# Four graph layers on one core: the exponential moved to the front of ScalarE's tick in the attention-head stage

### Which function is being tuned?

```python
def _L3_gnn_ref(feats, adj_mat, fc_w, fc_b, q_w, q_b, k_w, k_b, fp_w, fp_b):
    feat_proj = (feats @ fc_w + fc_b).reshape(bs, n, HEADS, dim).transpose(0, 2, 1, 3)
    q = feat_proj @ q_w + q_b
    k = feat_proj @ k_w + k_b
    logits = q + jnp.swapaxes(k, -1, -2)
    masked = logits + (1.0 - adj_mat[:, None]) * NEG
    masked = jax.nn.leaky_relu(masked, negative_slope=0.01)
    attn = jax.nn.softmax(masked, axis=-1)
    out = attn @ feat_proj
    out = out.transpose(0, 2, 1, 3).reshape(bs, n, HEADS * dim)
    out = out @ fp_w + fp_b + feats
    return jax.nn.sigmoid(out)
```

### What was edited?

ScalarE's loop issues the exponential of unit t-2 as the first instruction of tick t, ahead of the leaky step of unit t-1, the copy of unit t-5 and the transfer of the values. The other engines' programs are as they were.

```diff
             for t in TICKS:
                 g, h = divmod(t, HEADS)
+                if 0 <= t - 2 < UNITS:
+                    exponent(t - 2)
                 if 0 <= t - 1 < UNITS:
                     leaky(t - 1)
                 if 0 <= t - 5 < UNITS:
                     keep_A(t - 5)
                 if chunk_of(t - 1):
                     keep_V(*chunk_of(t - 1))
                 if h == 7 and 0 <= g + 2 < NG:
                     high_hT(g + 2)
                 if h == 3 and 0 <= g + 1 < NG:
                     high_kq(g + 1)
-                if 0 <= t - 2 < UNITS:
-                    exponent(t - 2)
                 if t in (2, 3):
                     apply_e(2, ((0, 1), (2, 3))[t - 2])
```

### Where does the old version spend its time?

One profiled execution on the slowest core, in us unless ns is written; L12 is line 12 of the kernel. 1 busy time (PEld: TensorE's weight loads), 2 busy tenths in 40 slices (PEclk: granted clock), 3 DMA queues, 4 the chain that ended last, 5 costly groups with the idle time before them and its releaser, 6 DMA issues.

```text
span 953.9 us, 18631 instructions
## 1 busy us (share of the span) xinstructions
PE 876.8 (92%) x5433; PEld 760.7 (80%) x5433; DVE 754.1 (79%) x2717; ACT 779.1 (82%) x1581; POOL 654.2 (69%) x560
## 2 busy tenths in 40 slices
PE   4677689999999999999999977779999999999997
PEld 3666568888888888888888866658888888888886
DVE  4798967666666666666669999988999999999885
ACT  3799787777777777777776647989999999999996
POOL 3387525555555655656556756679999999999896
PEclk9999999999999999999999989999999999999999
DMA  7241000000000000000000012110100111011100
GB/s 211 67 128 39 2 1 1 1 1 1 1 1 1 1 1 1 1 1 2 1 1 1 22 35 73 53 36 16 49 26 26 28 33 43 27 27 28 32 22 23
DMA packets 48138, 25.36 MB, mean 27 GB/s; under 512 B 2851, under 2 KB 47606, under 8 KB 48038
## 3 DMA queue, kind: packets, MB, share of 16 engines
q1 hardware_dynamic: 46768, 23.44, 8.6%
q10 hardware_dynamic: 1078, 0.53, 0.2%
q0 software_dynamic: 192, 0.20, 0.1%
HBM read 18.92 MB, written 4.19 MB: 24 GB/s over the span
## 4 chain that ended last, share of the span: by engine, by line
PE 46%; POOL 26%; DVE 10%; issue 10%; ACT 7%; DMA 1%; SPq 1%; DVEq 0%; POOLq 0%; ACTq 0%
POOL edges L418 13%; PE ps L1105 11%; PE ps L1107 11%; PE ps L1106 11%; PE ps L1158 6%; POOL gT_all L411 6%; POOL edges L411 6%; PE ps L1137 4%; ACT work L787 3%; DVE bn L448 2%; ACT work L833 1%; DVE mv L454 1%; DMA hT_all<-in_L_gnn_fc_w 1%; DVE gT_all L583 1%; ACT hT_all L914 1%
## 5 line engine op out<-in xcount | busy, mean ns | idle before, releaser
L386 POOL TENSOR_TENSOR work<-hT_all,work 128x512 f32<-128x512 f32 x80 | 120.9, 1511 | 174.2 <-ACT work L879 174.2
L1105 PE MATMUL ps<-split,gru_w 128*128 128x512 f32 x480 | 195.2, 407 | 1.4 <-DVE split L596 1.4
L1107 PE MATMUL ps<-split,gru_w 128*128 128x512 f32 x480 | 188.1, 392 | 0.0
L1106 PE MATMUL ps<-split,gru_w 128*128 128x512 f32 x480 | 187.2, 390 | 0.0
L418 POOL TENSOR_TENSOR edges<-edges,small 128x512 f32<-128x512 f32 x128 | 140.0, 1094 | 0.0
L1250 PE MATMUL ps<-hT_all,edges 128*128 128x128 f32 x1024 | 135.8, 276 | 0.0
L390 POOL TENSOR_TENSOR work<-work 128x512 f32<-128x512 f32 x80 | 129.4, 1618 | 6.3
L1250 PEld LDWEIGHTS ps<-hT_all,edges 128*128 128x128 f32 x1024 | 125.6, 192 | 1.0
L619 DVE SCALAR_TENSOR_TENSOR work<-ps,gate_b,work 128x512 f32<-128x512 f32 x80 | 60.1, 751 | 72.1 <-ACT work L871 72.0
L596 DVE TENSOR_TENSOR split<-hT_all,split 128x512 fp32r<-128x512 f32 x80 | 72.5, 907 | 51.2 <-ACT split L854 51.2
L1107 PEld LDWEIGHTS ps<-split,gru_w 128*128 128x128 f32 x480 | 90.1, 188 | 20.6
(11 more groups left out here) (171 smaller groups left out, 2275.1 us busy)
## 6 DMA issues: line engine op xcount, KB each, us to landing
gT_all<-in_adj SPq DMA_DIRECT2D x32, 256.0 KB, 2.9
x_all<-in_x SPq DMA_DIRECT2D x16, 256.0 KB, 3.3
work<-in_adj SPq DMA_DIRECT2D x16, 256.0 KB, 2.7
out_x<-x_all SPq DMA_DIRECT2D x16, 256.0 KB, 2.3
gru_w<-split SPq DMA_DIRECT2D x64, 4.0 KB
gru_w<-gru_w SPq DMA_DIRECT2D x64, 4.0 KB
hT_all<-in_L_gnn_fp_w ACTq DMA_DIRECT2D x1, 512.0 KB, 8.6
hT_all<-in_L_gnn_fc_w SPq DMA_DIRECT2D x1, 512.0 KB, 8.9
```

The source lines that it names most:

```text
L386: pool.tensor_tensor(flat(diff[:, b]), hT_all[:, g], flat(cand_n[:, b]), ALU.subtract).then_inc(c_d, 1)
L1105: pe.matmul(ps[:, bank], hi, split[:, b, src], start=start, stop=False)
L1106: pe.matmul(ps[:, bank], lo, split[:, b, src], start=False, stop=False)
L1107: return pe.matmul(ps[:, bank], hi, split[:, b, src + 1], start=False, stop=stop)
```

### How long did it take before?

| what | value |
|---|---|
| median of 3 runs | 956.06 us |
| the profiled execution's own time | 955.69 us |
| its span | 953.9 us |
| mean granted TensorE clock | 0.991 of full speed |
| TensorE matmuls (PE), busy | 876.8 us, 92% |
| ScalarE (ACT), busy | 779.1 us, 82% |
| VectorE (DVE), busy | 754.1 us, 79% |
| GpSimd (POOL), busy | 654.2 us, 69% |
| line 962, the exponential | 128 times |

### Did it help?

New time over old: 1.019, so slower.

The changed kernel takes 975.28 us (median of 5 runs, 974.38 to 977.21), the kernel before 957.91 us (5 runs, 955.24 to 958.93). The ratio is 1.019, 95% interval 1.0173 to 1.0207: slower by 17.4 us between the medians, clear of the spread of the runs; whether it is more or less than 2% the interval leaves open. The profiled execution took 977.15 us, its span is 975.3 us, and the mean granted clock 0.985.

A forecast was written before the change was run, and what follows sets the result against it. The prediction took TensorE to bound the head stage at 19.69 us a group. ScalarE's ticks sum to 20.1 us, plus 0.5 for late subtractions: 20.6, so 0.9 over 16 groups, 14.5 us more: 970 us, range 963 to 977.

The forecast's parts named there:

- the ring: Head stage: leaky step, GpSimd's subtraction, exponential and next leaky step in sequence take 2.32 us, so plain ticks exceed 2.00.
- TensorE sets the pace before the change: Head stage, 700 to 900 us: TensorE busy 199.78 us of 200, a group takes 19.69 us, ScalarE just able to follow.
- Ticks with more on ScalarE hide the ring: ScalarE, per group: ticks 0 and 2 take 2.77 us, ticks 3, 6 and 7 2.52; only 1, 4, 5 rise to 2.32.
- The subtraction is late behind GpSimd's power and mask steps: GpSimd's queue: power and mask steps make the next subtraction late, estimated at 0.5 us more a group, giving 20.6 us.
- 0.9 us a group over 16 groups: Head stage: 20.6 us a group against 19.69, over 16 groups 14.5 us, about 970 us in all.
- The way to the other side: Head stage: extra operations and TensorE's queue hide the ring, TensorE's rare waits go; about 954 us; faster given 0.04.

### Why was the prediction right?

The main cause is a ring of waits between ScalarE and GpSimd. With the exponential first, the leaky step, GpSimd's subtraction and the exponential of one unit must all lie within one tick of ScalarE. A plain tick (one with ScalarE's four operations only) then takes 2.30 us, where these four take 2.00, and the kernel goes from 957.91 to 975.28 us. Shortening the subtraction alone, from 1.04 to 0.61 us, brings the changed kernel back to 957.0 us; taking as much work from the normalization, which lies outside the ring on the same engine, leaves it at 967.9 us. With the exponential second in the tick and one rounding transfer moved ahead of it the kernel took 956.32 us, although both transfers to TensorE still follow the exponential.

Point by point:

- *TensorE sets the pace before the change, and ScalarE and GpSimd just follow.* Right. With the ring opened and the rounding transfer early, TensorE is busy 200.00 us of 200, and the time comes back to that of before.
- *The ring takes 0.71 + 1.04 + 0.05 + 0.52 = 2.32 us.* Right: 2.30 and 2.32 us in the plain ticks 5 and 1.
- *Ticks with more on ScalarE hide the ring: 2.77, 2.77, and three of 2.52 us.* Right for ticks 0 and 2 (2.77 us each), 3 (2.58) and 6 (2.52). Tick 7 took 2.99 us.
- *The subtraction is late behind GpSimd's power and mask steps, estimated at 0.5 us a group.* The mechanism is there, but this is the term that was too small. The ring and ScalarE's extra work sum to 20.06 us, one whole group took 20.97, so the rest is 0.91 us. Behind the power step, tick 4 takes 2.72 us instead of 2.32, which is 0.40 us. Tick 7 holds 0.47 us: the subtraction starts 0.3 us late behind the mask step and takes 1.42 us instead of 1.04, because VectorE's residual sum L743 runs beside it. The other ticks hold 0.04 us. That slow operation was in the trace of before too, but on the normalization (1.49 us at 805.89 us, beside L743 at 805.71), where nothing waited for it. With half of the normalization, which brings the subtraction forward, ticks 4 and 7 took 2.32 and 2.65 us and a group 20.26 us.
- *0.9 us a group over 16 groups, about 970 us.* The stage lost 1.23 us a group (20.95 against 19.72 us over twelve groups). Tick by tick, ticks 1, 4 and 5 rose by 0.32, 0.63 and 0.28 us and the others by next to nothing: tick 7 took 2.96 us before the change as well, since ScalarE there waited 0.33 us for TensorE. Against the kernel before, its late subtraction only took the place of that wait. It still counts in the changed kernel: with half of the normalization the tick took 2.65 us, and the group was shorter by that as well. From the first leaky step to the last the stage went from 940.3 - 631.5 = 308.8 to 962.5 - 634.0 = 328.5 us, 19.7 us more; the drain behind it is 0.9 us shorter. The traces thus show 18.8 us where the medians differ by 17.4; the 1.4 us between stay open. (The profiled executions as a whole differ by 21.5 us; 2.5 us of that stand ahead of the stage, where nothing was changed.) The time lies inside the range of 963 to 977 us, 5 us above its middle: the change cost 17.4 us and not 14.5, and the kernel before took 957.91 us over five runs, where the forecast started from 956.06.
- *The way to the other side: TensorE spared its rare waits, about 954 us.* It needs the ring open. With the exponential second and the rounding transfer early the waits for the normalized values are gone, and the gain is there but small: ratio 0.9974 (0.9958 to 0.9989), 956.32 against 959.07 us.

What I did not foresee is that an open ring is not enough. With the exponential merely second the kernel took 964.29 us, since once a group VectorE, waiting for the rounding transfer L945, was late for a leaky step by 0.48 us; moving that transfer ahead removed it. And putting the transfers first, with exponential and leaky step behind them, made the kernel slower still, 1004.62 us. By its waits a second ring lay over the first, from the leaky step over GpSimd's normalization and TensorE to ScalarE's copy of the result; no run tested that one by itself.

### What carries over to other kernels?

In a software pipeline whose engines each run a fixed order, look for every pair of operations on one engine that have another engine's work between them, and count how many slots separate the two. Moving the later one ahead in the loop body shortens that distance. Where it falls under the other engine's time, the first engine stands still in each tick. Add up the ring from the starts of its steps, set it against the tick that the engine needs by itself, and add what else stands in the other engine's queue: here that was more than half of the loss (0.69 of 1.23 us a group, by the run with half of the normalization). The total of a wait does not rank it: VectorE waited 28.3 us for L945 in the changed kernel, and halving the subtraction recovered all of the loss with 10.9 us of that wait still there. With the ring opened by putting the exponential second, 19.0 us of the same wait went with the 7 us that were left.

### What did the runs show of the hardware?

In these traces an elementwise operation of VectorE that reads two SBUF tiles (L743, the residual sum) holds up one of GpSimd. VectorE's timeline of the changed kernel:

```profile
792.12 0.69 DVE L737 TENSOR_TENSOR gT_all<-ps,work 128x512 f32<-128x512 f32 x1
...
794.40 0.85 DVE L677 SCALAR_TENSOR_TENSOR nmr_e<-mv_e,rstd_e 128x4 f32<-128x4 f32 x1
...
796.86 0.69 DVE L743 SCALAR_TENSOR_TENSOR x_all<-gT_all,x_all 128x512 f32<-128x512 f32 x1
```

L743 ran from 796.86 to 797.55 us, and the subtraction that began at 797.03 took 1.42 us instead of 1.04. L737 is as large but reads one of its two inputs from PSUM; the subtraction beside it (from 791.89 us) took its usual 1.04. Three traces agree in size. 0.52, 0.59 and 0.42 us of L743 were left when GpSimd's operation began (at 797.03 us in the changed kernel, at 805.89 before, at 800.25 with L743 in tick 1), and it took 0.38, 0.45 and 0.28 us longer: each time 0.14 us less than was left. It works the other way too: L677, an operation on 128x4 values that took 0.15 us at its shortest in this trace, began at 794.40 beside the subtraction of 794.20 and took 0.85 us. It ended at 795.25, and the subtraction at 795.24.

The Trainium skill, page "SBUF — State Buffer", section "SBUF: two separate sides", says that a VectorE operation with two SBUF inputs and a GpSimd operation that reads SBUF share a port pair as an exclusive lock, which whoever starts first keeps for its whole instruction. By that rule, the trace agrees in kind; in size the hold-up was 0.14 us shorter than what was left of L743 by its record.
